# Causal attention in a macaron block: query halves as outer loop, in an order planned at build time

### What is the reference?

```python
x = x + 0.5 * ffn(layernorm(x))     # ffn: down(silu(gate(x)) * up(x)), weights from 4-bit codes
x = x + attn(layernorm(x))
x = x + 0.5 * ffn(layernorm(x))     # the same weights again

def attn(h):
    q, k, v = split(h @ qkv_w + qkv_b, 3)          # 32 heads x 16 each
    q, k = rope(q, cos, sin), rope(k, cos, sin)
    scores = einsum('bqhd,bkhd->bhqk', q, k) / 4.0
    scores = scores + (1.0 - tril(ones(s, s))) * -66504.0
    ctx = einsum('bhqk,bkhd->bqhd', softmax(scores), v)
    return ctx @ out_w + out_b
```

### What was edited?

The outer loop of attention is now the query half: sixteen periods, first the eight groups of the first half (four steps each), then the eight of the second half (eight steps each). The buffers of stacks, exponents and contexts exist for each half. The list for every engine is made at build time by a small scheduler (`middle_orders`): it knows each piece of work with a cost, what it waits for and where it takes one of the three side banks, and picks for TensorE, among the pieces that are ready, the one of highest rank; the projection stands nearly last in rank. The projection of the second half, cut into pieces of three matmuls, may be placed among the steps of the first half; the output projection of the first half, also cut, among the steps of the second; three units of the last feed-forward part, of the first half of rows, come ahead of the rest. In the maximum pass the two row slots are worked in turn, also in the mask matmuls, into two banks. The negated maxima of a period are turned by one transpose instead of four matmuls, and go to `stack_q` by way of a DRAM tensor, one write and two reads, instead of four reads from eight partitions. The last feed-forward part has its units in the order of `SECOND`, with the same matmuls.

```diff
+        stack_q = [[at(f"stack_q{half}{n}", kib, [P, 2, HALF], F32R) for n, kib in enumerate(places)]
+                   for half, places in enumerate(((0, 8, 16), (116, 128, 68)))]
+        stack_k = [[at(f"stack_k{half}{n}", kib + 4, [P, 2, (half + 1) * HALF], F32R) for n, kib in enumerate(places)]
+                   for half, places in enumerate(((0, 8, 16), (116, 128, 68)))]
+        probs = [[[at(f"probs{half}{a}{b}", base + 8 * a + 4 * b, [P, 2, HALF], F32) for b in range(2)]
+                  for a in range(2 + half)] for half, base in enumerate((52, 28))]
...
+        PERIODS = [(half, g) for half in range(2) for g in range(GROUPS)]
+        STEPS = [(p, kt) for p, (half, g) in enumerate(PERIODS) for kt in range((half + 1) * HT)]
+        STEP_AT = {step: k for k, step in enumerate(STEPS)}
+        LAST_STEP = [max(k for k, step in enumerate(STEPS) if step[0] == p) for p in range(len(PERIODS))]
...
+                for pair in ([[[0, 2], [1, 3]]] if 2 * width <= BANK else [[[0], [1]], [[2], [3]]]):
+                    MAX_PAIRS[st // HT].append([(st, c, width, heads) for heads in pair])
...
+            units = [("qk", 0), ("qk", 1), ("qk", 2), ("qk", 3)]
+            units += [("v", 0), ("v", 1), ("qk", 4), ("qk", 5), ("v", 2), ("v", 3), ("qk", 6), ("qk", 7)]
...
+            for kind, i in units + [("qk", 8), ("qk", 9), ("v", 4), ("qk", 10), ("qk", 11), ("v", 5), ("qk", 12),
+                                    ("qk", 13), ("v", 6), ("qk", 14), ("qk", 15), ("v", 7)]:
+                high = i >= (QK_UNITS // 2 if kind == "qk" else HT)
...
+                projected_low += [] if high else [(kind, i, KT - 1)]
+            projected = [("qk", QK_UNITS - 1, KT - 1), ("v", ST - 1, KT - 1)]
...
+            for p, (half, g) in enumerate(PERIODS):
+                if g < 3:
...
+                for r in range(3):
+                    free = [("score", p - 3, PERIODS[p - 3][0] * HT + HT - 1, 1)] if g >= 3 else projected if half else []
+                    pace = [("score", p - 2, r * (1 + PERIODS[p - 2][0]), 0)] if p >= 2 and g != 0 else []
...
+                    columns = sum(len(heads) * width for _, _, width, heads in pair)
+                    masks = sum(len(heads) for st, c, width, heads in pair if c + width == (st + 1) * P)
+                    add("pe", "max", ("max", p, k), 0.12 + columns * 0.00024 + masks * 0.09,
+                        [("load", p, r) for r in range(3)], names)
+                    for r in range(2):
...
+                add("pe", "rows", ("rows", p), 0.2, [("negate", p)], [("rows", p)])
+                takers["rows", p] = ("take_rows", p)
+                add("act", "rows", ("take_rows", p), 0.25, [("rows", p)])
+                add("sp", "rows", ("rows_out", p), 0.1, [("take_rows", p)], landing=2.2)
+                add("sp", "rows", ("rows_in", p), 0.2, [("rows_out", p)], landing=2.2)
...
+                        before = [("exp", *STEPS[step - 1], pair)] if step else projected_low
+                        add("pe", "score", ("score", p, kt, pair), 0.1 + columns * 0.00045,
+                            before + ([("rows_in", p)] if kt == 0 and pair == 0 else []))
...
+            for half in range(2):
+                for t in range(HT):
+                    st = half * HT + t
+                    add("pe", "out", ("octx", st), 0.65, [("ctx", half * GROUPS + GROUPS - 1), ("lo", QK_UNITS - 1)], [("octx", st)])
...
+                    for kt in range(KT):
+                        add("pe", "out", ("oproj", st, kt), 0.69, [("octx_lo", st), ("wo", KT - 1)], [("oproj", st)] if kt == 0 else [])
...
+            LAG, SOON = 0.07, 0.03
+            free = {"pe": 0.0, "act": 0.0, "dve": 7.0, "pool": 9.0, "sp": 0.0}
...
+                    now = free[engine]
+                    soon = [head for head in heads if head[0] <= now + SOON]
+                    if soon:
+                        picks.append((now, engine, min(soon, key=lambda head: head[1] if engine == "pe" else head[0])))
+                    elif heads:
+                        first = min(heads)
...
+        SECOND = [(mt, 0) for mt in range(PRELUDE)]
+        SECOND += [(mt, half) for mt in range(PRELUDE, MT) for half in range(2)] + [(mt, 1) for mt in range(PRELUDE)]
...
+                if kind == "rows_out":
+                    p = at_item[0]
+                    sp.wait_ge(*taken(("rows", p)))
+                    if p:
+                        sp.wait_ge(max_rows_in, 32 * p)
+                    sp.dma_start(max_row_parts.rearrange("j a t s -> (j a t) s"), max_rows[:, :].bitcast(F32)
+                                 ).then_inc(max_rows_out, 16)
+                if kind == "rows_in":
+                    p = at_item[0]
+                    half, g = PERIODS[p]
+                    sp.wait_ge(max_rows_out, 16 * (p + 1))
+                    for jj in range(2):
+                        sp.dma_start(stack_q[half][g % 3][SLOT * jj + KA:SLOT * jj + KB, :, :].bitcast(F32),
+                                     max_row_parts.rearrange("(a j) b t s -> j b a (t s)", j=2)[jj]).then_inc(max_rows_in, 16)
...
-                for h, j in enumerate(heads):
-                    jj, a = j % 2, j // 2
-                    rows = slice(jj * SLOT, jj * SLOT + KA)
-                    half_rows = slice(jj * SLOT, jj * SLOT + SLOT)
-                    end = (h + 1) * width
-                    ins = pe.matmul(ps[:, bank, end - width:end], stack_q[g % 3][rows, a, st * P:(st + 1) * P],
-                                    stack_k[g % 3][rows, a, c:c + width], start=True, stop=not diagonal,
-                                    tile_position=(jj * SLOT, 0))
-                    if diagonal:
-                        pe.matmul(ps[:, bank, end - P:end], ident_rows[half_rows, 0, :], mask_rows[half_rows, 0, :],
-                                  start=False, stop=False, tile_position=(jj * SLOT, 0))
-                        ins = pe.matmul(ps[:, bank, end - SLOT:end], ident_rows[half_rows, 1, :],
-                                        mask_rows[half_rows, 1, SLOT:P], start=False, stop=True,
-                                        tile_position=(jj * SLOT, 0))
-                ins.then_inc(side_ready, 1)
...
+            def score_max(p, k):
...
+                for h in range(len(MAX_PAIRS[half][k][0][3])):
+                    for part in ("scores", 0, 1):
+                        for r in range(2):
+                            st, c, width, heads = MAX_PAIRS[half][k][r]
+                            bank, end, a = side_bank(("max", p, k, r)), (h + 1) * width, heads[h] // 2
+                            diagonal = c + width == (st + 1) * P
+                            if part == "scores":
+                                rows = slice(r * SLOT, r * SLOT + KA)
+                                last[r] = pe.matmul(ps[:, bank, end - width:end], q[rows, a, st % HT * P:(st % HT + 1) * P],
+                                                    kk[rows, a, c:c + width], start=True, stop=not diagonal,
+                                                    tile_position=(r * SLOT, 0))
+                            elif diagonal:
+                                rows = slice(r * SLOT, (r + 1) * SLOT)
+                                last[r] = pe.matmul(ps[:, bank, end - P + part * SLOT:end], ident_rows[rows, part, :],
+                                                    mask_rows[rows, part, part * SLOT:P], start=False, stop=part == 1,
+                                                    tile_position=(r * SLOT, 0))
+                for r in range(2):
+                    last[r].then_inc(side_ready, 1)
+
```

More of the change, by code:

```diff
@@ L142, in macaron_block @@
+        wT2 = [at(f"wT2{n}", (0, 152)[n], [P, 2, 1024], F32R) for n in range(2)]
+        hs2 = [at(f"hs2{n}", 84 + 8 * n, [P, 2, 2, HALF], F32R) for n in range(2)]
+        hid2 = [at(f"hid2{half}", (100, 8)[half], [P, MT, HALF], F32) for half in range(2)]
+        silu2 = at("silu2", 36, [P, 2, HALF], F32)
         ps = top.enter_context(nc.psum_tensor("ps", [P, 8, BANK], F32))
@@ L208, in macaron_block @@
         qk_lo_ready = sem("qk_lo_ready")
[L209 to L212, removed]
+        rows_written = [[sem(f"rows_written_{part}{n}") for n in range(2)] for part in ("hi", "lo")]
+        stack_loaded = [[sem(f"stack_loaded{half}{n}") for n in range(3)] for half in range(2)]
         side_ready = sem("side_ready")
@@ L216, in macaron_block @@
         neg_max_ready = sem("neg_max_ready")
-        max_rows_in = [sem(f"max_rows_in{half}") for half in range(2)]
+        max_rows_out = sem("max_rows_out")
+        max_rows_in = sem("max_rows_in")
         scored = sem("scored")
@@ L270, in macaron_block @@
[L270 to L303, removed]
@@ new lines, in macaron_block @@
+        ORDERS, SIDES, TAKERS, PLANNED = middle_orders()
+        SIDE_AT = {item: k for k, item in enumerate(SIDES)}
+        READY = []
+        for kind, *at_item in ORDERS["pe"]:
+            if kind in ("qk", "v", "oproj") and at_item[1] == KT - 1:
```

(112 more changed lines are left out.)

983 lines of the change are left out of this document (508 added, 475 removed).

### Where does the old version spend its time?

One profiled execution on the slowest core, in us unless ns is written; L12 is line 12 of the kernel. 1 busy time (PEld: TensorE's weight loads), 2 busy tenths in 40 slices (PEclk: granted clock), 3 DMA queues, 4 the chain that ended last, 5 costly groups with the idle time before them and its releaser, 6 DMA issues.

```text
span 1003.2 us, 13587 instructions
## 1 busy us (share of the span) xinstructions
PE 878.3 (88%) x4938; PEld 638.6 (64%) x4938; DVE 636.5 (63%) x841; ACT 436.4 (43%) x548; POOL 292.3 (29%) x293
## 2 busy tenths in 40 slices
PE   1649999996678989986899999999898999999997
PEld 1437777775466868754455455554377888888885
DVE  6888999999993668765688888888055111112131
ACT  4548666666561413221466666666822011011120
POOL 5445545456663026640042333212200000000000
PEclk9979999998788999985799999999989999999999
DMA  6213333333224824339242355220020232233555
GB/s 161 90 64 126 125 125 125 125 125 105 89 100 178 310 83 160 107 114 118 56 63 31 38 66 66 40 28 2 2 84 1 95 115 84 86 123 105 190 196 181
DMA packets 38529, 102.38 MB, mean 102 GB/s; under 512 B 12479, under 2 KB 16447, under 8 KB 31295
## 3 DMA queue, kind: packets, MB, share of 16 engines
q1 hardware_dynamic: 38476, 101.69, 35.9%
HBM read 68.63 MB, written 32.65 MB: 101 GB/s over the span
## 4 chain that ended last, share of the span: by engine, by line
PE 57%; DVE 20%; issue 9%; ACT 7%; DMA 4%; POOL 1%; SPq 1%; DVEq 1%; ACTq 0%; POOLq 0%
PE ps L1414 6%; PE ps L1344 6%; PE ps L1200 6%; PE ps L1202 5%; PE ps L1201 5%; PE ps L1217 4%; PE ps L1219 4%; PE ps L1218 4%; ACT lines L660 4%; PE ps L1399 4%; DVE lines L884 3%; DVE maxima L1043 3%; DVE lines L868 2%; DVE t_neg L860 2%; DMA stack_q<-max_rows 2%
## 5 line engine op out<-in xcount | busy, mean ns | idle before, releaser
L1043 DVE TENSOR_REDUCE maxima<-ps 128x1 f32<-128x512 f32 (+3 forms) x320 | 186.2, 631 | 54.1 <-PE ps L1350 36.0
L1200 PE MATMUL ps<-xT_hi,wT 128*128 128x512 f32 x448 | 178.8, 399 | 25.6 <-DVE hid L897 19.8
L805 ACT ACTIVATE probs<-ps 128x1024 f32<-128x1024 f32 (+1 forms) x192 | 148.8, 810 | 107.5 <-PE ps L1399 105.5
L1202 PE MATMUL ps<-xT_lo,wT 128*128 128x512 f32 x448 | 175.6, 392 | 0.0
L1201 PE MATMUL ps<-xT_hi,wT 128*128 128x512 f32 x448 | 175.5, 392 | 0.0
L1344 PE MATMUL ps<-stack_k,stack_q 48*128 48x512 f32 (+3 forms) x384 | 125.7, 411 | 3.1 <-DVE maxima L1043 1.0
L897 DVE TENSOR_TENSOR hid<-silu_g,ps 128x512 f32 (+1 forms) x56 | 38.2, 682 | 126.6 <-PE ps L1202 126.6
L1200 PEld LDWEIGHTS ps<-xT_hi,wT 128*128 128x128 f32 x448 | 84.6, 189 | 51.2 <-DVE hid L897 14.2
L1217 PE MATMUL ps<-wT,hs 128*128 128x512 f32 x224 | 93.3, 417 | 25.9 <-POOL hs L365 16.4
L638 POOL TENSOR_SCALAR_AFFINE_SELECT probs<-probs 128x256 f32<-128x256 f32 x128 | 52.2, 408 | 213.1 <-ACT probs L805 210.2
L1399 PE MATMUL ps<-stack_q,stack_k 50*128 50x512 f32 (+3 forms) x384 | 98.3, 416 | 10.6 <-DMA stack_q<-max_rows 9.2
(11 more groups left out here) (108 smaller groups left out, 1413.2 us busy)
## 6 DMA issues: line engine op xcount, KB each, us to landing
wT<-weights_split SPq DMA_DIRECT2D x35, 1024.0 KB, 4.8
weights_split<-wT SPq DMA_DIRECT2D x21, 1024.0 KB, 4.9
stack_q<-qk_rows SPq DMA_DIRECT2D x42, 128.0 KB
stack_k<-qk_rows SPq DMA_DIRECT2D x42, 128.0 KB
qk_rows<-qk_hi SPq DMA_DIRECT2D x16, 256.0 KB, 2.0
qk_rows<-qk_lo SPq DMA_DIRECT2D x16, 256.0 KB, 2.0
codes<-in_L_ffn_gate_q SPq DMA_DIRECT2D x14, 256.0 KB, 4.5
codes<-in_L_ffn_up_q SPq DMA_DIRECT2D x14, 256.0 KB, 4.7
```

The source lines that it names most:

```text
L805: act.activation(probs[step % 3][pair][:, :, c:HALF], ps[:, 2 * pair:2 * pair + 2, c:HALF], ACT.Exp, scale=float(D) ** -0.5).then_inc(exp_ ...
L1043: dve.tensor_reduce(maxima[:, c // BANK, st, heads[0]:heads[-1] + 1:2], ps[:, side_bank(item), 0:len(heads) * width].rearrange("p (j n) -> ...
L1200: pe.matmul(bank, w[0], xT_hi[:, kt, cols], start=kt == 0, stop=False)
L1202: ins = pe.matmul(bank, w[0], xT_lo[:, kt, cols], start=False, stop=kt == KT - 1)
```

### How long did it take before?

| what | value |
|---|---|
| time before, median of 3 runs | 1015.85 us (1006.29 to 1017.7) |
| the profiled execution's own time | 1004.95 us |
| span of the profiled execution | 1003.2 us |
| busy, share of the span: PE, PEld | 878.3 us (88%), 638.6 us (64%) |
| busy, share of the span: DVE, ACT, POOL | 636.5 us (63%), 436.4 us (43%), 292.3 us (29%) |
| mean granted TensorE clock | 0.95 of full speed |
| projection to last group of attention and output projection | about 370 to 775 us of the span |

### What did the forecast say?

TensorE was taken to set the steady groups' time, with VectorE close behind and neither full at the seams. Gains of 20 us (first seam), 15 (steady part) and 15 (end), together 50 from 1015.85, gave 966 us, range 930 to 1000.

### Faster or slower?

Slower: a run takes 8.4% more time than it did.

The changed kernel takes 1095.72 us (median of 4 runs, 1093.95 to 1098.41) against 1011.07 us of the kernel before in the same series. The ratio is 1.084, with a 95% interval of 1.075 to 1.092: some 85 us slower. The forecast was counted from the 1015.85 us that the kernel before took in its first series. The profiled execution took 1093.95 us, with a span of 1092.2 us.

The account below looks back on a forecast made before the run.

Parts of the forecast that it names:

- the steady part of the sum: Steady groups, 520 to 700 us: mask matmuls overlapping in both row slots save at most 32 of 180 us; 15 taken.
- The first seam: From 449 to 495 us, first scores wait for maxima transfers: up to 22 of 46 us come back, 20 taken.
- The filling: At the first seam, the second half's projection fills the wait before first scores; counted within the 20 us there.
- The end: From 700 to 775 us: half the output projection moves up among the steps, the tail overlaps better; 15 us taken.
- The other side: First half's short periods: DRAM trips about 10 us each spend 50 us, interleaving some 15 more; 1030 us; slower 0.08.

### Why was the prediction wrong?

**The result.** From 1015.85 us, 966 us were forecast, 50 us faster, with a chance of 8% for slower. The kernel took 1095.7 us against 1011.1 us, a ratio of 1.084 (1.075 to 1.092).

**The step that failed.** It was the steady part of the sum, the gain in the groups from mask matmuls that overlap: "worked in turn in both row slots they may overlap to about half, but VectorE's 147.9 us leaves at most 32 of the 180 us, and I take 15". The overlap came: 512 mask matmuls count 40.4 us of busy time, where they counted 101 us before. The gain did not. The step asked how much VectorE has to do, not when it may begin. As the two row slots are worked in turn here, two maximum tiles are finished and handed over together, they hold two of three banks from start to end, and the next pair waits until the first of them is read. VectorE's idle time before its reductions went from 54.1 to 113.5 us, and TensorE's waits for VectorE in this pass from 1.0 to 36.3 us at the matmuls and from 48.9 to 88.6 us at their weight loads. In place of a gain of 15 us stands a loss: with the pairs alone put into the kernel before, it took 37 us more (1053.6 against 1016.5 us, ratio 1.039, 1.032 to 1.045), and with the tiles of the changed kernel written one by one, each handed over when done, it took 29 us less (1066.7 us). Both runs change the turns and the handing over at once, so the share of each isn't shown. The Trainium skill, TensorEngine Tiling (Array Packing), "Gotcha 1: PSUM Pressure", says that row tiling raises the pressure on PSUM, as different row tiles write to different banks. By that rule, the traces agree: a pair holds two of the three banks, and TensorE's 36.3 us are waits for one of them.

**The main cause, and what made it large.** The largest cause that the runs isolate is the pairs, with 29 of the 85 us. They cost that much because TensorE waits more often and is then granted less clock. In the kernel before with the pairs alone, a group of the same 280 matmuls took 33.5 us at a clock of 1.00, against 31.5 us without pairs; others took 40 to 43.5 us at 0.73 to 0.83, against 32.5 us. That the clock is a cause in that kernel was shown by adding work: with each score matmul issued twice, 384 more, it took 1051.3 us, as without them (1053.6 us), and of its four steady groups the two that reached a clock of 1.00 took 37.0 and 37.5 us, less than the lighter ones at 0.73 to 0.83. In the whole change the granted clock ahead of the last exponent fell from 0.94 to 0.80, and the stretch grew from 364.5 to 475.5 us. There the same 384 matmuls left the time where it was within the intervals (1101.5 against 1095.7 us) and raised the clock of that stretch only from 0.80 to 0.83, so how much of the whole loss is the clock's isn't shown. The Trainium skill, TensorE: Matmul & The Clock Gate, section "What's actually happening", says it in one sentence: "the default state is throttled, and activity releases the throttle". By that rule, the runs agree: with 384 matmuls more the mean clock of the kernel with pairs rose from 0.913 to 0.941. The prediction had a low clock in its own rows (0.67 in the first seam) and used it only as something to be won there, never as something that the change could lose in the groups.

**The first seam.** 20 us were to come back. First scores did come earlier, at 425 instead of 470 us, but the work behind them is spread out again: projection and first half's groups together took 208.5 us, where the projection before and 28% of its groups' time, the first half's share by columns, are some 180 us (an estimate). And a seam of 48.5 us at a clock of 0.70 opened between the halves, where the second half's first maximum pass has no steps to hide it. The prediction had no term for it. Part of it was a queue in the wrong order: the load of the output weights stood ahead of the stack loads. With that mended the kernel took 1083.8 us, 12 us less; on top of single tiles it gave 2.7 us, within the spread.

**The filling.** The second half's projection among the steps was held to fill waits. With the projection put ahead of the steps the kernel took 1101.6 us, and projection and first half together took 209 us either way. The filling was worth 6 us as measured, with intervals of the ratios that overlap (1.077 to 1.096 against 1.075 to 1.092).

**The end.** 15 us were forecast, and the part after the last exponent is 24 us shorter (277.5 to 253.5 us). But it is shorter mainly because half of the output projection was moved ahead, and that work counts 22 us of TensorE's busy time there. The term took moved work for saved work, so little of it can be a gain.

**The other side.** The way to slower that was named, trips of the maxima by way of DRAM of 10 us each, didn't come about. In the whole kernel the score matmuls waited 4.2 us for those rows, their weight loads 4.9 us. That slower had a chance at all was for a reason that played no part.

**What stays open.** With the tiles written one by one the change is still 5% slower than before (ratio 1.052, 1.045 to 1.059). Most of this stands in the projection with the first half's groups (205 us, against some 180 before by the estimate above) and in the seam (45.5 us), at clocks of 0.84, 0.88 and 0.66. The second half's groups, 198.5 us, are 14 us above the 184 us that would be their share by columns of the 255.5 us before (72%, an estimate). A plan made for single tiles (1073.3 us), the output weights loaded later (1064.0 us) and on top of that stack loads that aren't held back (1061.6 us) brought some 5 us of it back, within the spread. That short groups and a seam at a low clock are the price of the loop over halves is what these runs leave, by exclusion; no run took the loop over halves alone, nor the maxima's way by DRAM, so it isn't shown.

### What carries over to other kernels?

The busy time that two overlapping matmuls saved was worth nothing here, as their tiles were handed on together: count, for each ring of buffers, how many tiles the reader has in hand while the writer starts the next, and let a tile go when it is finished. Where a stage runs at full clock with two engines closely coupled, price a new wait on TensorE at both clock levels; here 2 us in a group of 32 became 7.5 to 11 us. Work that moves to another stage is not saved: look for what it costs there. In a planned order look for loads that stand in one queue behind a load with a later condition, and for every outer loop ask what hides its first lead-in.

### What did the runs show of the hardware?

Useless matmuls cost nothing where they came with a higher granted clock. In the kernel before with pairs, 384 more matmuls made TensorE's busy time from the start of the projection to the last exponents 361.7 us against 351.2 us, the kernel took the same time, and the two steady groups at a clock of 1.00 were 2.5 to 6.5 us shorter with them (37.0 and 37.5 us) than groups without them at 0.73 to 0.83. The clock also differed from group to group in one and the same loop: with pairs alone, groups with equal matmuls stood at 0.73, 0.83, 0.79, 0.83, 0.95 and 1.00 one after the other, the last two with some 2 us less work for VectorE.
